# Masks of the score maxima on VectorE for long query blocks, bf16 mask products for the rest, and the router's statistics a batch ahead

**Profiler page.** The page is one execution under the profiler, slowest core; times in us unless marked ns, Lnnn a source line. Parts: engine busy times, 40 slices in busy tenths (PEclk is TensorE's granted clock), DMA queues, the critical chain, the costliest instruction groups (busy, mean ns, idle before and its releaser), DMA issues. The chain is left out here.

```text
span 1731.1 us, 28226 instructions
## 1 busy us (share of the span) xinstructions
PE 1561.7 (90%) x10024; PEld 1302.6 (75%) x10024; DVE 885.3 (51%) x1890; ACT 594.5 (34%) x1220; POOL 499.2 (29%) x375
## 2 busy tenths in 40 slices
PE   2589999989999779999999999976599999999997
PEld 1477777867776567878878788865488888888886
DVE  6575676665664265464564554565233333333332
ACT  0014443434445333242333332311133333333333
POOL 4322213112200042342443432301133333333332
PEclk9689999999999879999999999996799999999999
DMA  2553254243250134343343442010682222222221
GB/s 68 105 106 82 54 89 103 52 83 95 51 91 14 63 108 127 111 128 107 131 116 109 142 107 49 18 25 13 237 257 38 39 38 38 39 39 38 38 37 25
DMA packets 96240, 138.84 MB, mean 80 GB/s; under 512 B 10880, under 2 KB 61824, under 8 KB 96112
## 3 DMA queue, kind: packets, MB, share of 16 engines
q1 hardware_dynamic: 76720, 106.89, 22.9%
q0 software_dynamic: 19392, 30.16, 10.1%
HBM read 79.18 MB, written 57.28 MB: 79 GB/s over the span
## 5 line engine op out<-in xcount | busy, mean ns | idle before, releaser
L1863 PE MATMUL ps<-W,xT 128*128 x1206 | 319.0, 400 | 8.5 <-DMA W<-w_scratch 8.5
L533 DVE TENSOR_REDUCE negm<-ps 128x1 f32<-128x512 f32 (+3 forms) x384 | 220.5, 598 | 111.8 <-PE ps L361 110.2
L455 ACT ACTIVATE prob<-ps 128x512 f32<-128x512 f32 x320 | 189.3, 600 | 226.0 <-PE ps L388 223.0
L1863 PEld LDWEIGHTS ps<-W,xT 128*128 128x128 f32 x1206 | 214.7, 190 | 43.6 <-issue 8.9
L1959 DVE TENSOR_TENSOR h<-sl,ps 128x256 f32<-128x256 f32 x201 | 84.6, 421 | 284.8 <-ACT sl L1929 284.8
L1838 POOL DMA_INDIRECT out<-yo,qs x67 | 106.2, 1586 | 308.6 <-ACT yo L1941 292.9
L358 PE MATMUL ps<-kp,qs 128*128 128x512 f32 (+3 forms) x512 | 166.1, 370 | 27.2 <-DMA kp<-qk_scratch 15.8
L1929 ACT ACTIVATE sl<-ps 128x256 f32<-128x256 f32 x201 | 77.0, 383 | 250.5 <-PE ps L1863 250.5
L358 PEld LDWEIGHTS ps<-kp,qs 128*128 128x128 f32 x512 | 93.4, 198 | 84.8 <-issue 49.4
L382 PE MATMUL ps<-qs,kp 128*128 128x512 f32 (+3 forms) x512 | 137.6, 332 | 1.5 <-DMA qs<-negT 1.5
L78 PE MATMUL ps<-W,hT 128*128 x402 | 129.9, 323 | 0.1
(11 more groups left out here) (260 smaller groups left out, 3557.2 us busy)
## 6 DMA issues: line engine op xcount, KB each, us to landing
W<-w_scratch SPq DMA_DIRECT2D x72, 256.0 KB, 5.8
qk_scratch<-qk SPq DMA_DIRECT2D x24, 512.0 KB, 2.8
qs<-qk_scratch SPq DMA_DIRECT2D x96, 128.0 KB
rt<-in_L_ffn_w SPq DMA_DIRECT2D x24, 384.0 KB, 4.6
w_scratch<-whi SPq DMA_DIRECT2D x24, 384.0 KB, 2.6
w_scratch<-wlo SPq DMA_DIRECT2D x24, 384.0 KB, 2.9
kp<-qk_scratch SPq DMA_DIRECT2D x96, 64.0 KB
x_sb<-in_L_attn_x POOLq DMA_DIRECT2D x8, 512.0 KB, 6.2
```

What stands on the lines that cost most here:

```text
L455: nc.scalar.activation(o, w, ACT.Exp, scale=HD ** -0.5).then_inc(exp_done, 1)
L533: nc.vector.tensor_reduce(dst, src, AX, ALU.max, negate=True).then_inc(max_evac, 1)
L1863: last = nc.tensor.matmul(ps[:, HB + s % 3, :], l, r, start=(n == 0), stop=(n == 5))
```

**Starting point.**

- time, median of 3 runs: 1731.2 us (1729.87 to 1733.3)
- profiled execution: time, span: 1732.83 us, 1731.1 us
- TensorE, VectorE, ScalarE, GpSimd busy over the span: 90%, 51%, 34%, 29%
- softmax stage, 240 to 320 us: TensorE, VectorE, ScalarE busy: 77.36, 55.93, 37.58 of 80 us
- softmax stage, 320 to 400 us: the same: 74.86, 48.48, 32.90 of 80 us
- softmax stage, 400 to 480 us: the same: 78.05, 52.44, 36.14 of 80 us
- linear stage, 720 to 1140 us: TensorE, VectorE, ScalarE busy: 406.01, 221.42, 131.72 of 420 us
- one 128x512 reduction for the maxima (line 533), 260 to 480 us: 687 ns
- products of the maxima's masks (line 361), of the exponentials' masks (line 388): 384, 320

**Computes.**

```python
xn = _layernorm(x)                                    # x: 8 batches x 512 x 256
# softmax attention: 16 heads of 16, 4 key/value heads
scores = einsum('bhqd,bhkd->bhqk', q, k) / sqrt(16)
scores = where(causal, scores, -inf)
attn = softmax(scores, axis=-1)                       # exp(score - row maximum)
y = x + einsum('bhqk,bhkd->bhqd', attn, v) @ wo
# mixture of experts
probs = softmax(_rmsnorm(y, g2) @ gate)               # the router
w, idx = top_k(probs, 2)
out = y + sum over experts e of comb[:, e] * (silu(yn @ w1[e]) * (yn @ w3[e]) @ w2[e])
```

**Change tried.** The mask and identity of the mask products become bf16. Query blocks 3 and 2 lose the mask product: VectorE adds the causal mask and takes the maximum in one `tensor_tensor_reduce`, which writes the masked scores back to PSUM. The maxima are kept positive in a narrow tile (16 columns per block) and are negated after the transposition. The loop over the steady parts is written out. The router's statistics, scaling and stores of batch n move from the head of part n into part n - 1, the statistics in four pieces between the evacuations of queries 4 to 7.

```diff
-        identr = sb("identr", [P, 2, P], F32R)
-        maskr = sb("maskr", [P, 2, P], F32R)
+        identb = sb("identb", [P, 2, P], BF16)
+        maskb = sb("maskb", [P, 2, P], BF16)
...
-        mask = rs[:, 0, 0:P]
+        causal = sb("causal", [P, S])
+        mask = causal[:, S - P:S]
...
-        negm = sb("negm", [P, NJ, P])
+        maxs = sb("maxs", [P, NJ, NH])
...
# TensorE, maxima
-                        nc.tensor.matmul(ps[:, MAXB + i % 3, x * w:(x + 1) * w], qs[par][:, n, j * P:(j + 1) * P],
-                                         kp[par][:, a, n // 2, 0:w], start=(x == 0), stop=False)
-                    diag = ps[:, MAXB + i % 3, 0:nh * w].rearrange("p (a k) -> p a k", k=w)[:, :, w - P:w]
-                    nc.tensor.matmul(diag, identr[:, 0, :], maskr[:, 0:nh, :], start=False, stop=True).then_inc(max_psum, 1)
+                        last = nc.tensor.matmul(ps[:, MAXB + i % 3, x * w:(x + 1) * w], qs[par][:, n, j * P:(j + 1) * P],
+                                                kp[par][:, a, n // 2, 0:w], start=(x == 0), stop=(nh == 1))
+                    if nh == 2:
+                        diag = ps[:, MAXB + i % 3, 0:nh * w].rearrange("p (a k) -> p a k", k=w)[:, :, w - P:w]
+                        last = nc.tensor.matmul(diag, identb[:, 0, :], maskb[:], start=False, stop=True)
+                    last.then_inc(max_psum, 1)
...
# TensorE, exponentials
-                    nc.tensor.matmul(diag, maskr[:, 0, :], identr[:, 0:len(starts), :], start=False, stop=True).then_inc(exp_psum, 1)
+                    nc.tensor.matmul(diag, maskb[:, 0, :], identb[:, 0:len(starts), :], start=False, stop=True).then_inc(exp_psum, 1)
...
# VectorE, maxima
-                    nc.vector.tensor_reduce(dst, src, AX, ALU.max, negate=True).then_inc(max_evac, 1)
+                    if len(heads) == 2:
+                        last = nc.vector.tensor_reduce(maxs[:, j, n:n + NU + 1:NU], scores.rearrange("p (a k) -> p a k", k=w),
+                                                       AX, ALU.max)
                     else:
+                        c = heads[0] * NU + n
+                        last = nc.vector.tensor_tensor_reduce(scores, scores, causal[:, S - w:S], 1.0, -3.0e38,
+                                                              ALU.add, ALU.max, maxs[:, j, c:c + 1])
+                    last.then_inc(max_evac, 1)
...
# VectorE, shift
-                    nc.vector.tensor_copy(negT[:], ps[0:NH, FRONT, :]).then_inc(shift_evac, 1)
+                    nc.vector.tensor_scalar(negT[:], ps[0:NH, FRONT, :], -1.0, None, ALU.mult).then_inc(shift_evac, 1)
...
# the steady parts of the softmax stage, every engine
-            with eng.Fori(1, B // 2 - 1) as i:
-                m = 2 * i + 1
+            for m in range(3, B - 1, 2):
...
# linear stage, VectorE: out of the head of part b, into part b for batch n = b + 1
         def dve_part(dve, b, n):
-            dve_rstats(dve, b)
...
             for p in range(4, NP_):
                 query(p)
                 if n is None:
                     dve_table(dve, p - 4)
+                else:
+                    dve_rstats(dve, n, p - 4)
...
# linear stage, GpSimd
-            pool_rnorm(pool, b)
             pool_unit(pool, 4 * b)
...
             pool_unit(pool, 4 * b + 2)
+            if n is not None:
+                pool_rnorm(pool, n)
             pool_unit(pool, 4 * b + 3)
...
# linear stage, DMA queue: the stores of r1 (sync_r1) and of its scaled rows (sync_xf) for batch n
             sync_unit(sp, 4 * b)
             sync_unit(sp, 4 * b + 1)
+            if n is not None:
+                sync_r1(sp, n)
...
             sync_unit(sp, 4 * b + 2)
+            if n is not None:
+                sync_xf(sp, n)
             sync_unit(sp, 4 * b + 3)
```

More of the change, by code:

```diff
@@ L169, in softmax_attention @@
         exp_done = sem("exp_done")
+        causal_zero = sem("causal_zero")
         pv_done = sem("pv_done")
@@ L368, in pe_part @@
                     for j in range(NJ):
-                        last = nc.tensor.transpose(ps[:, FRONT, j * P:(j + 1) * P], negm[:, j, :], ident[:])
+                        last = nc.tensor.transpose(ps[0:NH, FRONT, j * P:(j + 1) * P], maxs[:, j, :], ident[:])
                     last.then_inc(shift_psum, 1)
@@ L526, in dve_part @@
                     dve.wait_ge(max_psum, NM_ * m + i + 1)
+                    if first(m) and i == 0:
+                        dve.wait_ge(causal_zero, 1)
                     w = (j + 1) * P
-                    src = ps[:, MAXB + i % 3, 0:w * len(heads)].rearrange("p (a k) -> p a k", k=w)
+                    scores = ps[:, MAXB + i % 3, 0:w * len(heads)]
                     if len(heads) == 2:
-                        dst = negm[:, j, n:n + NU + 1:NU]
-                    else:
-                        dst = negm[:, j, heads[0] * NU + n:heads[0] * NU + n + 1]
-                    nc.vector.tensor_reduce(dst, src, AX, ALU.max, negate=True).then_inc(max_evac, 1)
+                        last = nc.vector.tensor_reduce(maxs[:, j, n:n + NU + 1:NU], scores.rearrange("p (a k) -> p a k", k=w),
+                                                       AX, ALU.max)
+                    else:
+                        c = heads[0] * NU + n
+                        last = nc.vector.tensor_tensor_reduce(scores, scores, causal[:, S - w:S], 1.0, -3.0e38,
+                                                              ALU.add, ALU.max, maxs[:, j, c:c + 1])
+                    last.then_inc(max_evac, 1)
                 elif what == "shift":
@@ L568, in prepare_weights @@
             for c in range(2):
-                nc.vector.tensor_copy(identr[:, c, :], ident[:])
-                last = nc.vector.tensor_copy(maskr[:, c, :], mask)
+                nc.vector.tensor_copy(identb[:, c, :], ident[:])
+                last = nc.vector.tensor_copy(maskb[:, c, :], mask)
             last.then_inc(weights_ready, 1)
@@ L622, in pool_part @@
             if first(f):
+                nc.gpsimd.memset(causal[:, 0:S - P], 0.0).then_inc(causal_zero, 1)
                 nc.gpsimd.memset(ones, 1.0)
@@ L625, in pool_part @@
                     nc.gpsimd.memset(v32[i][:], 0.0)
-                nc.gpsimd.memset(negm[:], 0.0)
                 pool_prep.link(pool, nc.gpsimd.memset(zrow[:], 0.0))
@@ L1370, in dve_part, with dve_rstats @@
                     dve_table(dve, 4 + i)
[L1374 to L1389, removed]
+        def dve_rstats(dve, b, part):
+            if part == 0:
+                n_steps.start(b)
+                dve.wait_ge(r1_ready, b + 1)
+            if part < 2:
+                for j in (2 * part, 2 * part + 1):
+                    last = nc.vector.bn_stats(st3[:, j, :], r1[:, j, :])
+                if part == 1:
+                    n_steps.link(dve, last)
+                    nc.vector.memset(pad[:], 0.0)
+            elif part == 2:
+                for j in range(NJ):
+                    last = nc.vector.bn_aggr(mv3[:, j, :], st3[:, j, :])
+                n_steps.link(dve, last)
+            else:
+                mean, var = (mv3[:, :, i:i + 1].rearrange("p j o -> p (j o)") for i in range(2))
+                n_steps.link(dve, nc.vector.tensor_tensor(ms[:], mean, mean, ALU.mult))
+                nc.vector.scalar_tensor_tensor(out=ms[:], in0=ms[:], scalar=RMS_EPS, in1=var,
+                                               op0=ALU.add, op1=ALU.add).then_inc(ms_ready, 1)
+                n_steps.end()
         def dve_logits(dve, b):
@@ L1593, in sync_load, with sync_r1, sync_xf, sync_part @@
             sp.dma_start(r1[:], y2_v[n]).then_inc(y2_loaded, 16)
-        def sync_part(sp, b, n):
+        def sync_r1(sp, b):
             sp.wait_ge(r1_ready, b + 1)
             sp.dma_start(out_v[b], r1[:]).then_inc(r1_stored, 16)
-            if first(b):
-                sync_raw(sp, 0)
+        def sync_xf(sp, b):
             sp.wait_ge(xf_ready, b + 1)
             sp.dma_start(xf_v[b], r1[:]).then_inc(xf_stored, 16)
+        def sync_part(sp, b, n):
             if n is not None:
@@ L1635, in _ @@
             sp.dma_start(graw[:], gate.rearrange("(k p) e -> p k e", p=P)).then_inc(gate_loaded, 16)
+            sync_r1(sp, 0)
+            sync_raw(sp, 0)
+            sync_xf(sp, 0)
             program(sp, sync_part)
@@ L1705, in _ @@
             pool.wait_ge(bob_loaded, 16)
+            pool_rnorm(pool, 0)
             program(pool, pool_part)
@@ L1748, in _ @@
             dve_r1(dve, 0)
+            for i in range(4):
+                dve_rstats(dve, 0, i)
             dve.wait_ge(sel_loaded, 16)
```

**Outcome.** New time over old: 0.9822, so faster.

| | before | after |
|---|---|---|
| time, median | 1732.25 us (1729.87 to 1739.58, 4 runs) | 1700.94 us (1698.78 to 1702.06, 4 runs) |
| profiled execution: time, span | 1732.83 us, 1731.1 us | 1700.72 us, 1698.9 us |
| maxima of the first batch turned over to the exponentials (the shift row: VectorE writes `negT`, once a batch; in the profile) | 104.4 us | 104.4 us |
| the same for the last batch | 542.4 us | 519.8 us |
| linear stage: column sums of the first batch (VectorE writes `kss`) | 671.2 us | 645.0 us |

The ratio is 0.9822, 95% interval 0.9805 to 0.9839: 31 us off; the two profiled executions are 32.2 us apart. By their landmarks, the softmax stage gave 22.6 us, the way from there to the first column sums 3.6 us, the seven batches after them 5.2 us, and the rest under 1 us.

What follows compares the result with a forecast made beforehand. The prediction took TensorE to set the softmax stage's pace and summed 22 (removed masks) + 6 (bf16) + 4 (loop) + 9 (linear stage) = 41 us off 1731.2, so 1690 us, range 1672 to 1714.

Steps and rivals of the forecast that it cites:

- TensorE sets the pace of the softmax stage, and what leaves its stream leaves the span: Softmax stage: TensorE busy 77 to 78 of each 80 us, VectorE 48 to 56, so removed TensorE work should shorten the span.
- Each removed mask product is worth 0.06 to 0.11 us, 22 us in all: Softmax stage: removing 256 of 384 maxima's mask products saves 15 to 28 us, counted as 22.
- bf16 saves 0.01 to 0.02 us on each of 448 masks, 6 us: Remaining 128 + 320 masks: same columns, shorter weight loads, 0.01 to 0.02 us each, about 6 us.
- The masked maximum costs VectorE what the plain one did: Softmax stage, VectorE: the new operation costs about the 687 ns of the 512-wide reduction; VectorE stays some 30% idle.
- The written-out loop ends its turn, 4 us: Softmax loop: unrolling ends a 3.7 us stall on issue and some register work, 4 us.
- The router's share a batch ahead gives 9 of 13.7 us: Linear stage: TensorE's waits of 8.3 us for kf and 5.4 us for normalised rows mostly go, 9 us counted.
- The strongest way to the other side: Softmax stage: masked maximum takes twice 0.69 us, some 150 us more on VectorE, ending near 1745 us; slower overall given 0.07.
- the masks' 28: Softmax stage: the forecast's 22 us for removed mask products together with its 6 us for bf16 masks.

**Why the prediction was right in direction and 10 us too hopeful.**

The main cause of the gain is work and waiting that left TensorE's path in two stages. In the softmax stage 256 mask products are gone: in two kernels with the loop written out and float32r masks, a batch took 63.3 us with all of them and 61.5 us without the 256. In the linear stage the router's statistics no longer stand at the head of a batch: that part alone took 1719.14 us where the kernel before took 1729.59 (ratio 0.9932, 0.9914 to 0.9950). The whole is 1700.94 against 1732.25 us.

- *TensorE sets the pace of the softmax stage, and what leaves its stream leaves the span.* The first half held: outside the loop's turn a batch became 2.2 to 3.0 us shorter, all steady batches now take 61.1 to 61.2 us, and VectorE, busy 56 of 80 us, is not the limit. The second half failed in part. TensorE's waits for results of VectorE (the maxima, the normalised outputs) were 6.5 us over four batches with the 256 products and 9.9 us without, so some 0.8 us a batch of what was saved came back as waiting. The prediction counted nothing for this, with VectorE some 30% idle. With VectorE's masked maximum made a plain one the waits stayed at 9.9 us, against 10.6; what would shorten them no run shows.
- *Each removed mask product is worth 0.06 to 0.11 us, 22 us in all.* This is the term that was mis-sized. A batch gained 1.8 us for 32 products, 0.056 us each with VectorE's new work against it and about 0.06 without: 12.6 us over the seven steps from batch to batch (14.4 us between the first and last shift rows of the two traces, as the first step gained more). The upper end was the price where an exponential follows the maximum. At one place the stretch from the maximum's product to the mask of the exponential behind it took 0.58 us with the mask and 0.47 without, and over the 22 places of a batch where an exponential follows it fell by 0.10 us each: both the 0.06 us between the mask's start and the next product's and the 0.05 us of delay behind went. With the 0.8 us of new waiting added to the 1.8 us, some 2.6 us a batch left the stream, 0.08 us a product (an estimate from these figures); a third of it did not reach the span. The first batch gained nothing: its maxima were turned over at 104.4 us before and after.
- *bf16 saves 0.01 to 0.02 us on each of 448 masks, 6 us.* Too much, and no row stood behind this size. With float32r put back into the changed kernel it took 1699.84 us, the same, and the maxima of the last batch were turned over 2.3 us later in the trace, 0.005 us for each mask. With bf16 alone in the kernel before, the time was 1731.43 us against 1728.18. The Trainium skill, "TensorE: Matmul & The Clock Gate", section "Weight-path perf modes — Fast Weight Load (FWL) and DoubleRow", says that non-FP32 weights of 128 columns load faster, about twice as fast as measured there. The load agrees, 96 ns after 190. But the stream gained little by it: the next product started 0.04 us behind the mask instead of 0.06, and the one after it 0.32 us later instead of 0.29. From the kernel with float32r put back to the changed one, and with TensorE's waits left out, the distances from the masks of a batch to the next products shrank by 3.5 us, and those from its other products grew by 2.9.
- *The masked maximum costs VectorE what the plain one did.* The operation did (698 against 687 ns), but the read-out of 140 ns behind each was not foreseen. With the mask left out of those maxima, so that both extra costs go, a batch took 60.9 us: the oversight is worth 0.2 us a batch, and 1 to 2 us in the first, which has no exponentials to cover it (its maxima were turned over at 102.7 and 103.4 us in two kernels with the plain maximum, at 104.4 to 104.6 us in three with the masked one).
- *The written-out loop ends its turn, 4 us.* In the trace it does, and is worth 5.4 us (69.0 to 63.6 us for that step). The stall is 3.7 us of this. Behind TensorE's 3.7 us of standing still the granted clock was 0.55 from 361 to 368 us, mostly the lower level of 1.2 GHz, which the prediction did not have. That 4 us came near 5.4 is luck as far as that goes. In the time it is not seen: the written-out loop alone took 1727.8 against 1728.18 us, from 4.5 us faster to 2.1 us slower, and a kernel with the plain maximum and the loop put back was no slower by its ratio than the one without (0.9816 against 0.9823, an interval of 0.9792 to 0.9855). How much of the 31 us is the turn's stays open, between nothing and 4.5 us.
- *The router's share a batch ahead gives 9 of 13.7 us.* The size held: put into the kernel before alone, this part gave 8.6 to 14.9 us. The waits on kf (VectorE's key features) and on the normalised rows went. What took back the rest was not, as the prediction had it, the pieces between the query evacuations: TensorE now waits 8.5 us for va, ScalarE's copies of the value products, and behind two of these waits the granted clock fell (0.57 and 0.61 over 4 us each). The copies stand behind the weight unit that ScalarE splits at the head of a part. In four batches that unit starts 27.5 to 28.6 us after the column sums of the batch before, where it was 26.5 to 27.6. The lateness is there from the load of xb on: the new store of r1 stands ahead of it in the DMA queue, and GpSimd's bias on xb starts 9.7 to 9.9 us after the column sums instead of 7.8 to 8.1. A run that moved this store behind the load brought the bias back to 7.9 to 8.7 us, but then GpSimd's scaling of r1 waited for the store (4.5 us in the batch looked at) and held the split behind it, and the unit started at 28.6 to 30.1 us. That run took 1704.0 us, cut the wait on va only to 7.0 us and made another. So either link alone is enough to make the unit late; what the wait on va would be with neither, no run shows.
- *The strongest way to the other side: VectorE becomes the limit.* The masked maximum at twice the 0.69 us, some 1745 us in all, did not come; the operation took 0.70 us.

Of the sum of 41 us, the masks' 28 came out at some 15 to 17 by the trace: 12.6 to 14.4 us for the removal, 2.3 us for bf16, and 17.2 us for both between the traces of before and after, with the turn's 5.4 us taken off. The linear stage came out at 8.8 us by the landmarks of the same two traces, close to its 9. The gap between 41 and 31 us is the masks' term.

**What to carry to other kernels.**

What a small product costs in a dense stream is the distance from its start to the next product's, and the delay that it leaves on the product behind. What leaves the stream need not leave the span, though: where the busiest engine waits for another one's results at fixed places, part of the saving comes back as longer waits there, and it is read from the waits and not from the other engine's idle share. A shorter weight load is to be counted together with the products behind it: here they took back most of it. When work is moved a batch ahead, follow the queues it is put into (here GpSimd's and the DMA queue's): what was first in line there comes later, and its consumer can become the new wait.

**What was not expected of the hardware.**

A loop's turn that shows as 5 to 6 us in the profiled execution of four kernels (single steps of 69.0, 69.9, 69.1 and 66.1 us among steps of 63.5 or 61) did not show in the medians of two comparisons. The later stages spread by as much: from the first column sums to the last, three kernels with the same linear stage took 466.7, 469.7 and 468.1 us. One trace of each kernel is too little for a difference of 5 us outside the stretch where it arises. Part of the turn is a fall of the granted clock, 0.55 from 361 to 368 us behind TensorE's 3.7 us without work. The same happened in the linear stage behind much shorter waits of 1.8 and 2.0 us.
